# A graph and feed-forward block of 1250 nodes: vector sums moved into a wait, transposes moved into aggregations, and the last store split

## The edit

Four things change in the last stage. The second aggregation (tile 1) writes the other two banks of `pw` and doesn't wait for the first to be taken; the first `ffn_out` waits for it instead. The transposes of tile 1's z and of the last tile's z are issued inside an aggregation and between the halves of an `ffn_out`. VectorE's two sums of an even tile's output stand inside the next `finish_rows`, one between asking for the inverse root and using it, one after z. `ffn_out` waits for each third of the hidden layer by itself. The last tile is stored in two column halves, its first 112 rows by SyncE and its last 13 by ScalarE's queue.

```diff
-                for t in range(NT):
+                for t in range(NT - 1):
                     sp.wait_ge(s_yd7, 2 * t + 2)
                     for lo, hi in SHARES:
                         sp.dma_start(out_t[lo:hi, t, :], Y7[lo:hi, t % 2, :]).then_inc(s_st7[t % 2], 16)
-                for j in range(2):
-                    sp.wait_ge(s_st7[j], 32 * NB)
+                for g in range(2):
+                    half = slice(g * HALF, (g + 1) * HALF)
+                    sp.wait_ge(s_yd7, 2 * NT - 1 + g)
+                    lo, hi = SHARES[0]
+                    sp.dma_start(out_t[lo:hi, NT - 1, half], Y7[lo:hi, 1, half]).then_inc(s_st7[1], 16)
+                sp.wait_ge(s_st7[0], 32 * NB)
+                sp.wait_ge(s_st7[1], 32 * NB + 32)
...
-                    def aggregate(t, exact):
+                    def aggregate(t, exact, between=None):
 
-                        if t:
+                        if t >= 2:
                             pe.wait_ge(s_od, t)
                         for s in range(NT):
+                            if between and s == NT - 2:
+                                between()
...
-                                    ins = nc.tensor.matmul(pw[0:P, 0, g, 0:HALF], c, x if exact else x.bitcast(F32),
+                                    ins = nc.tensor.matmul(pw[0:P, t == 1, g, 0:HALF], c, x if exact else x.bitcast(F32),
...
-                    def ffn_out(t):
+                    def ffn_out(t, between=None):
                         b, j = divmod(t, 2)
-                        if j == 0:
-                            pe.wait_ge(s_g7, MH * b + MH)
                         if t == 0:
                             pe.wait_ge(s_ul, 2 * NT)
+                            pe.wait_ge(s_od, 2)
                         for g in range(2):
+                            if g and between:
+                                between()
                             if t:
                                 pe.wait_ge(s_yd7, 2 * t - 1 + g)
                             for m in range(MH):
+                                if j == 0 and g == 0:
+                                    pe.wait_ge(s_g7, MH * b + m + 1)
...
-                        aggregate(2, exact)
-                        turn_z(NT + 1)
+                        aggregate(2, exact, lambda: turn_z(NT + 1))
...
-                            for j in range(2):
-                                ffn_out(2 * b + j)
-                                if b < NB - 1:
-                                    turn_z(NT + 2 * b + 2 + j)
+                            ffn_out(2 * b)
+                            if b < NB - 1:
+                                turn_z(NT + 2 * b + 2)
+                            if b < NB - 2:
+                                ffn_out(2 * b + 1)
+                                turn_z(NT + 2 * b + 3)
+                            else:
+                                ffn_out(2 * b + 1, (lambda: turn_z(2 * NT - 1)) if b < NB - 1 else None)
...
+                lo, hi = SHARES[1]
+                for g in range(2):
+                    half = slice(g * HALF, (g + 1) * HALF)
+                    act.wait_ge(s_yd7, 2 * NT - 1 + g)
+                    act.dma_start(out_t[lo:hi, NT - 1, half], Y7[lo:hi, 1, half]).then_inc(s_st7[1], 16)
...
-                def finish_rows(t):
+                def finish_rows(t, out_of=None):
...
-                    nc.vector.scalar_tensor_tensor(x, pw[0:P, 0, :, 0:HALF], dinv[:, t:t + 1], x,
+                    nc.vector.scalar_tensor_tensor(x, pw[0:P, t == 1, :, 0:HALF], dinv[:, t:t + 1], x,
                                                    ALU.mult, ALU.add).then_inc(s_od, 1)
...
-                    z_of(NT + t, inverse_deviation(t, t + 1))
+                    asked_at = inverse_deviation(t, t + 1)
+                    if out_of is not None:
+                        output(out_of, 0, 1)
+                    z_of(NT + t, asked_at)
+                    if out_of is not None:
+                        output(out_of, 1, 2)
                     ch(nc.vector.tensor_tensor(XR[:, t, :], XR[:, t, :], bp, ALU.add))
 
-                def output(t):
-                    if t >= 2:
+                def output(t, g0=0, g1=2):
+                    if t >= 2 and not g0:
                         dve.wait_ge(s_st7[t % 2], 32 * (t // 2))
-                    for g in range(2):
+                    for g in range(g0, g1):
...
-                for b in range(NB):
-                    if 0 < b < NB - 1:
+                for b in range(NB - 1):
+                    if b:
                         finish_rows(2 * b + 2)
-                    if b < NB - 1:
-                        finish_rows(2 * b + 3)
-                    output(2 * b)
+                    finish_rows(2 * b + 3, out_of=2 * b)
                     output(2 * b + 1)
+                output(NT - 2)
+                output(NT - 1)
```

## The program it belongs to

```python
x = x + gnn_attention(layernorm(x))          # layer 1
x = x + routed_ffn(layernorm(x))             # layer 2
# layer 3: two graph convolutions; the second one ends in a sum over edges
h = relu(gcn_conv(layernorm(x), W1, b1))
x = x + gcn_conv(h, W2, b2)                  # dinv * (counts^T @ (dinv * (h @ W2))) + b2
# layer 4: a feed-forward net on each row
z = layernorm(x)
x = x + gelu_tanh(z @ W0.T + b0) @ W1.T + b1 # 768 -> 384 -> 768
```

## The kernel as it stood

| | |
|---|---|
| time, median of 3 runs | 1016.12 us (1015.55 to 1020.09) |
| time of the profiled execution | 1018.48 us |
| its span, first to last instruction | 1016.7 us |
| TensorE matmul busy | 985.9 us (97%) |
| VectorE busy | 596.1 us (59%) |
| ScalarE busy | 312.1 us (31%) |
| granted TensorE clock, mean | 0.995 of full speed |
| chain that ended last | TensorE 89%, VectorE 5%, issue 3%, ScalarE 2%, GpSimd 1% |

### Profiler output for the unedited kernel

The page is one execution under the profiler, slowest core; times in us unless marked ns, Lnnn a source line. Parts: engine busy times, 40 slices in busy tenths (PEclk is TensorE's granted clock), DMA queues, the critical chain, the costliest instruction groups (busy, mean ns, idle before and its releaser), DMA issues.

```text
span 1016.7 us, 15893 instructions
## 1 busy us (share of the span) xinstructions
PE 985.9 (97%) x5716; PEld 797.7 (78%) x5716; DVE 596.1 (59%) x1266; ACT 312.1 (31%) x888; POOL 67.7 (7%) x134
## 2 busy tenths in 40 slices
PE   8999999999999999998999999999999999999997
PEld 6777678999999999986566656667996557888885
DVE  8887799999999999995123237541111112333331
ACT  3444344665565566443111121221111110110100
POOL 2100000000000000133122211000000000000000
PEclk9999999999999999999899999999999999999999
DMA  6000010111111111017772539122001006010101
GB/s 161 2 1 1 1 56 13 40 38 38 42 46 46 52 37 37 14 58 252 242 248 84 187 124 305 46 82 98 1 1 46 1 1 180 19 31 31 31 8 55
DMA packets 40017, 69.99 MB, mean 69 GB/s; under 512 B 21074, under 2 KB 24926, under 8 KB 39448
## 3 DMA queue, kind: packets, MB, share of 16 engines
q1 hardware_dynamic: 37321, 58.85, 18.3%
q0 software_dynamic: 2080, 10.23, 3.1%
q10 hardware_dynamic: 559, 0.16, 0.1%
HBM read 50.10 MB, written 19.12 MB: 68 GB/s over the span
## 4 chain that ended last, share of the span: by engine, by line
PE 89%; DVE 5%; issue 3%; ACT 2%; POOL 1%; DVEq 0%; POOLq 0%; ACTq 0%
PE O L972 19%; PE pw L1148 15%; PE pc L840 8%; PE pa L1177 7%; PE O L969 6%; PE pw L1210 6%; PE ph L1065 5%; PE py L1089 5%; PE pa L1222 3%; PE pf L805 2%; PE pw L1236 2%; PE pf L840 2%; PE pct L817 1%; PE pt L1136 1%; PE pt L1052 1%
## 5 line engine op out<-in xcount | busy, mean ns | idle before, releaser
L972 PE MATMUL O<-X,masks 125*125 125x260 f32 x1200 | 276.6, 329 | 0.0
L969 PE MATMUL O<-X,CSR 125*125 125x130 f32 x1080 | 244.6, 227 | 0.0
L972 PEld LDWEIGHTS O<-X,masks 125*125 125x125 f32 x1200 | 221.3, 187 | 0.1
L1800 DVE SCALAR_TENSOR_TENSOR masks<-a2b,NA,CSR 125x375 fp32r<-125x375 f32 (+1 forms) x360 | 211.9, 647 | 6.1 <-PE O L972 4.6
L969 PEld LDWEIGHTS O<-X,CSR 125*125 125x125 f32 x1080 | 203.6, 189 | 0.0
L2066 DVE SCALAR_TENSOR_TENSOR UL<-pw,dinv,UH 125x768 fp32r<-125x768 f32 x20 | 20.3, 1017 | 107.7 <-ACT UH L1534 107.7
L1148 PE MATMUL pw<-W 128*125 128x384 f32 x240 | 79.1, 486 | 0.8 <-ACT W L1527 0.8
L840 PE MATMUL pc<-ohs_a,ohd 125*125 125x512 f16 x375 | 77.4, 345 | 0.7 <-DVE ohs_a L1610 0.7
L1148 PE MATMUL pw<-region,xr_or_h 128*125 128x384 f32 x240 | 77.6, 486 | 0.0
L1148 PEld LDWEIGHTS pw<-region,xr_or_h 128*125 128x125 f32 x240 | 45.0, 188 | 32.1
L1610 DVE TENSOR_SCALAR ohs_a<-iota,srcf 125x1250 f16<-125x1250 f16 x128 | 69.4, 542 | 0.0
(11 more groups left out here) (254 smaller groups left out, 1440.8 us busy)
## 6 DMA issues: line engine op xcount, KB each, us to landing
a2b<-a_rows SPq DMA_DIRECT2D x12, 610.4 KB
W<-in_L_ffn_W SPq DMA_DIRECT2D x4, 1152.0 KB
WM<-in_L_ffn_W SPq DMA_DIRECT2D x4, 1152.0 KB
xr_or_h<-in_x SPq DMA_DIRECT2D x10, 336.0 KB
XH<-in_x SPq DMA_DIRECT2D x12, 280.0 KB
z_rows<-region SPq DMA_DIRECT2D x10, 336.0 KB
region<-y_rows SPq DMA_DIRECT2D x10, 336.0 KB
x_rows<-xr_or_h SPq DMA_DIRECT2D x10, 336.0 KB
```

Of the source, the lines that this page charges most:

```text
L969: nc.tensor.matmul(O[0:P, bank, d - d0, 2 * DP:4 * DP], CSR[:, s, d * P:(d + 1) * P], X[:, buf, s, 4:6, :].rearrange("p k d -> p (k d)"), ...
L972: ins = nc.tensor.matmul(O[0:P, bank, d - d0, 0:4 * DP], kept, X[:, buf, s, 0:4, :].rearrange("p k d -> p (k d)"), start=s == 0, stop=s == ...
L1800: nc.vector.scalar_tensor_tensor(masks[:, s, 0:(d1 - d0) * P], a2b[:, buf, d0 * P:d1 * P], NA1[:, s, bass.ds(h, 1)], CSR[:, s, d0 * P:d1 * ...
```

## Timing with the edit

The kernel now needs 1.1% less time.

After the change the kernel takes 1006.87 us (median of 4 runs, 1005.12 to 1009.1), against 1016.56 us before (median of 4 runs, three of them those of the table before). The ratio is 0.9892, with a 95% interval from 0.9872 to 0.9912. The medians lie 9.7 us apart, and the profiled spans 1016.7 - 1006.4 = 10.3 us.

What follows compares the result with a forecast made beforehand. TensorE was taken to bound the changed stage, the gain being its removed waits and a shorter tail: 1.2 + 4.2 + 1.9 + 0.5 + 0.7 = 8.5 us. Predicted 1007.8 us, range 1005.5 to 1011.5.

Steps and rivals of the forecast that it cites:

- The four waits for the sums: Out-products' waits for VectorE's sums, about 1.04 us in each of four blocks; all 4.2 us taken as gained.
- The two copies of transposed rows: Hidden products' two waits of about 0.95 us for ScalarE's copy of a transposed z; 1.9 us gained, copies running under matmuls.
- The second aggregation in its own banks: TensorE's wait for VectorE before the second aggregation, 1.18 us, goes because that aggregation has its own banks.
- the wait before the third: Half a microsecond before the third aggregation stays, as it still waits for the second to be taken.
- The last out-product's wait for ScalarE's last GELU: Wait of 0.56 us for the last GELU, covered by the product's first two thirds; 0.5 us gained.
- a wait priced at its shown idle: TensorE in the changed stage: the gain is the sum of the waits that go, no matmul, transpose or sum changing.
- 0.7 us from the store in parts: Last store, 4.55 us: half the columns leave earlier, the rest over two queues; a fixed part stays, 0.7 us gained.
- The way to end slower: Sum ahead of z delays z and its transpose, four smaller transfers take longer; about 1019 us; slower by over 0.5%: 0.03.

## Afterwards

### Why the prediction was right

A time of 1007.8 us was predicted and 1006.87 us measured. The mechanism held: TensorE bounds the last stage, and the gain is the sum of its waits that go. Two kinds of term were off in opposite ways: the waits were worth 9.8 to 9.9 us in place of 7.8, and the store in parts at most some tenths in place of 0.7 us. That the time came out within 1 us of the forecast is in part because these two errors offset each other. (The terms add up to 8.5 us, which taken from 1016.12 us is 1007.6 us; the forecast stands 0.2 us above its own sum.)

"The stage" below is the stretch from the start of the first aggregation matmul to the start of the last vector sum; it took 164.61 us before the change and 154.72 us after.

**The main cause.** The gain comes from waits of TensorE that went, and above all from VectorE's order: its two sums of an even tile's output now stand ahead of the bias add of the next tile, the first of them in VectorE's wait for GpSimd's inverse root. Before, the second out-product of each of four blocks waited 1.04 us for the first sum. With the sums alone put back behind the bias add, the four waits returned and the stage took 159.90 us in place of 154.72 us: 5.18 us of the 9.89 us by which the whole change shortened it.

**The four waits for the sums, taken as 4.2 us.** Right that they vanish whole, and that a sum fits into the 0.72 us for which VectorE waited for the root. They were worth 5.18 us. The place mattered less than the order: with the first sum behind the normalised rows z, still ahead of the bias add, the stage was only 1.21 us longer.

**The two copies of transposed rows, taken as 1.9 us.** Right: with both transposes put back at their old places ScalarE's copy stood in TensorE's way twice for 0.94 us. The stage was 2.37 us longer.

**The second aggregation in its own banks, taken as 1.18 us, and the wait before the third, taken to stay.** Right: the wait of 0.57 us before the third is there after the change too. With the banks shared again the third aggregation started 1.44 us later, counted from the first.

**The last out-product's wait for ScalarE's last GELU, taken as 0.5 us.** Right that splitting the wait by thirds of the hidden layer covers it. With one wait for the whole layer, the last out-product started 0.74 us later, counted from the last hidden product, and ran 0.10 us longer up to the last sum: 0.84 us.

**The step that was too small: a wait priced at its shown idle.** The eight waits that went show 1.18 + 4.2 + 1.9 + 0.56 = 7.8 us of idle, and the stage became 9.89 us shorter. Each wait costs about 0.25 us beyond what is shown: 0.17 us because the next product then starts behind the duration given to the work ahead of it, where without a wait it starts that much inside it, and 0.09 to 0.11 us because the first matmuls after a wait come slower (12 of them in 4.14 us in place of 4.04 us). The clearest sign is the kernel with the first sum behind z: it shows 0.2 us of idle in front of the out-products, and its stage is 1.21 us longer over four blocks.

**The step that was too large: 0.7 us from the store in parts.** The stretch behind the last vector sum went from 4.55 to 4.38 us, and with the store put back alone it was 4.18 us; over five kernels with the split store it lay between 3.36 and 4.58 us. Heavy traffic did end 0.4 to 0.7 us earlier (1.6 to 1.9 us after the last sum in place of 2.3 us), but the end of the span didn't follow it. What sets the 1.6 to 3.0 us between the last heavy traffic and the end of the span was not found, and whether the split gains or costs some tenths stays open.

**The way to end slower did not come about.** The prediction feared that the sum placed ahead of z would hold z and its transposes back. It did not: in the second block z starts 0.88 us after VectorE's step that feeds the root, as it did before the change. It runs from 919.10 to 919.78 us, and its transposes start at 923.96 us; TensorE shows no wait for z in any block. Nor did the four smaller transfers of the last store take longer than the two.

**What the time can't tell.** Profiled kernels whose work ahead of the stage is the same began it between 844.63 and 847.79 us, a spread of 3.2 us. The two that began it last (847.44 and 847.79 us) had a mean granted clock of 0.97 between 400 and 600 us, the others 0.98 or 0.99; in the stage it was 1.00 in all seven. Parts worth 1 to 2 us were therefore read from starts inside the stage, where the two kernels with the same order on TensorE and VectorE agree to 0.01 us (154.72 and 154.73 us), and not from the times.

### What to carry to other kernels

Where one engine is busy nearly all the time, price a wait by the distance between starts, with and without it, and not by the idle that the profile shows: here 1.04 us of idle was 1.30 us of time. On the engine that feeds it, put the short operation that frees a buffer ahead of the long one that nobody waits for yet, and use that engine's own waits for it. Before splitting a last store, see whether the end of the span follows the end of its traffic: here the traffic ended 0.4 to 0.7 us earlier, and the span showed no gain of that size.

### What the runs showed of the hardware that was not expected

A TensorE wait has a fixed part of about a quarter of a microsecond in these float32 products (0.17 us of lost overlap and 0.09 to 0.11 us at the restart), at a granted clock of 1.00 of full speed (2.4 GHz) in this stage of all seven profiles, whether the shown idle was 0.05 or 1.18 us. Starts alone don't tell an overlap of two products from a modelled end that lies too late. The Trainium skill's page "TensorE: Matmul & The Clock Gate", section "Step-by-step: what each phase is for", has the drain of one matmul overlap the fill of the next in a stream; the pairs of products that start 0.17 us inside the duration of the one before agree with it.

The 1.6 to 3.0 us at the end of the span, behind the last heavy traffic of the store, did not shrink visibly with the store's size or its spread over two queues: 1.9 and 2.3 us with the whole store, 1.6 to 3.0 us with the split one.
